# Reading the third maximum entry and the tail entry before the second half's denominators and exponential

## What was changed

ScalarE's third rise moves from behind both exponentials of the tile to between them. VectorE's read of the third entry and its tail reduction move from behind the second half's denominator addition to ahead of it. TensorE's and GpSimd's lists stay as they are.

```diff
@@ block.scalar
                             exp(p + 1, h)
                         if h == 0:
                             keep_rise(p + 1, second)
-                    keep_rise(p + 1, third)
+                            keep_rise(p + 1, third)
@@ block.vector
                     larger(p + 1, second)
+                    larger(p + 1, third)
+                    work = side_work(p, t)
+                    if work is not None and work[0] == "tail":
+                        reduce_last(p + 1, work[2])
                     gather(p, 2 * t + 1)
                     if t == 4 * CHUNKS and p + 1 < PAIRS:
                         shift_by(p + 1)
-                    larger(p + 1, third)
-                    work = side_work(p, t)
                     if work is not None:
-                        if work[0] == "tail":
-                            reduce_last(p + 1, work[2])
                         if work[0] == "sums":
                             take_sums(p - 1)
```

## What the kernel has to compute

```python
x = x + _L0_xattn_ref(...)      # one head, 6404 keys
x = x + _L0_ffn_ref(...)        # 8 experts
x = x + _L1_xattn_ref(_layernorm(x, axis=-1), ctx_1024, ...)
x = x + _L1_ffn_ref(...)

# _L1_xattn_ref: 16 heads of 64, 1024 queries, 6404 keys, all float32
q = (xn @ w_q).reshape(B, SQ, NUM_HEADS, DIM_HEAD)
k, v = jnp.split(context @ w_kv, 2, axis=-1)
...
scores = jnp.einsum('bqhd,bkhd->bhqk', q * SCALE, k)
attn = jax.nn.softmax(scores, axis=-1)
out = jnp.einsum('bhqk,bkhd->bqhd', attn, v).reshape(B, SQ, INNER)
return (out @ w_out + b_out) * jnp.tanh(gate[0])
```

## The kernel as it stood

| What | Value |
|---|---|
| median of three runs | 2542.11 us (2539.94 to 2542.33) |
| profiled execution | 2540.7 us, span 2538.7 us |
| TensorE matmuls | busy 2377.9 us, 94% of the span |
| VectorE | busy 1803.9 us, 71% |
| ScalarE | busy 1483.1 us, 58% |
| GpSimd | busy 1058.3 us, 42% |
| exponential (ScalarE, L1266) | 816 instructions, mean 1022 ns |
| denominator addition (VectorE, L1374) | 800 instructions, mean 1071 ns |
| maximum read (VectorE, L1350) | 672 instructions, mean 688 ns |
| rise (ScalarE, L1276) | 672 instructions, mean 598 ns |

### Its profile

How to read it: one execution, slowest core, us unless ns; L and a number is a source line. 1 busy time by engine, 2 the same in 40 slices (tenths; PEclk the granted TensorE clock), 3 DMA queues, 4 the chain that set the end, 5 groups by cost and what they waited for, 6 DMA issues and landing times. The chain is left out here.

```text
span 2538.7 us, 37457 instructions
## 1 busy us (share of the span) xinstructions
PE 2377.9 (94%) x12584; PEld 1238.0 (49%) x12584; DVE 1803.9 (71%) x2926; ACT 1483.1 (58%) x2007; POOL 1058.3 (42%) x925
## 2 busy tenths in 40 slices
PE   5899896799999999999999999999999999999996
PEld 3566596233544444444444444444444444444444
DVE  7533424786787787787787787878787878786563
ACT  0234232244777677767766776777676767765551
POOL 0000013400544554555454455445554545456880
PEclk7899898899999999999999999999999999999998
DMA  1000111244000000000000000000000000000002
GB/s 66 0 0 0 43 35 36 100 175 152 13 14 16 15 25 14 16 16 23 13 16 13 26 14 16 22 18 12 18 22 17 11 18 22 18 11 26 22 7 83
DMA packets 81742, 74.88 MB, mean 29 GB/s; under 512 B 4856, under 2 KB 65048, under 8 KB 81184
## 3 DMA queue, kind: packets, MB, share of 16 engines
q1 hardware_dynamic: 81568, 72.67, 8.6%
HBM read 41.71 MB, written 30.95 MB: 29 GB/s over the span
## 5 line engine op out<-in xcount | busy, mean ns | idle before, releaser
L1105 POOL TENSOR_TENSOR den<-den,p_ring 128x416 f32<-128x416 f32 (+1 forms) x800 | 970.7, 1216 | 846.8 <-ACT p_ring L1266 846.8
L1266 ACT ACTIVATE p_ring<-banks_d 128x1024 f32<-128x1024 f32 (+1 forms) x816 | 827.6, 1022 | 140.5 <-PE banks_d L1126 112.0
L1374 DVE TENSOR_TENSOR den<-den,p_ring 128x608 f32<-128x608 f32 (+1 forms) x800 | 852.6, 1071 | 40.6 <-ACT p_ring L1266 36.2
L1140 PE MATMUL banks_d<-p_ring,v 128*64 128x512 f32 (+1 forms) x3264 | 828.1, 611 | 0.0
L1350 DVE CUSTOM_DVE_ANT_0 rise<-banks_d,rise 128x512 f32<-128x512 f32 x672 | 462.3, 688 | 258.9 <-PE banks_d L1163 258.1
L1276 ACT ACTIVATE rise<-banks_d 128x512 f32<-128x512 f32 x672 | 401.7, 598 | 258.1 <-PE banks_d L1163 258.1
L1126 PE MATMUL banks_d<-q,kk 64*128 64x512 f32 x3264 | 540.2, 403 | 0.0
L1126 PEld LDWEIGHTS banks_d<-q,kk 64*128 64x128 f32 x3264 | 310.6, 186 | 89.4 <-ACT p_ring L1266 28.4
L1140 PEld LDWEIGHTS banks_d<-p_ring,v 128*64 128x64 f32 (+1 forms) x3264 | 183.2, 135 | 325.3 <-issue 240.3
L1163 PE MATMUL banks_d<-ahead,q 64*128 64x512 f32 x1344 | 308.3, 442 | 28.8 <-DVE maxbuf L1350 21.0
L1126 PE MATMUL banks_d<-q,kl 64*128 64x512 f32 x1632 | 334.2, 393 | 0.0
(11 more groups left out here) (219 smaller groups left out, 1863.6 us busy)
## 6 DMA issues: line engine op xcount, KB each, us to landing
v_scratch<-v_stage SPq DMA_DIRECT2D x100, 256.0 KB, 2.0
v<-v_scratch SPq DMA_DIRECT2D x96, 256.0 KB
o_scratch<-o_raw SPq DMA_DIRECT2D x8, 512.0 KB, 4.0
o_all<-o_scratch SPq DMA_DIRECT2D x8, 512.0 KB, 7.8
up<-in_c_fc SPq DMA_DIRECT2D x8, 256.0 KB, 2.7
down<-in_c_proj SPq DMA_DIRECT2D x8, 256.0 KB, 3.1
ctxT<-in_ctxT SPq DMA_DIRECT2D x1, 1602.0 KB, 11.9
ctxT<-in_ctxT SPq DMA_DIRECT2D x1, 1600.0 KB, 8.4
```

What stands on the lines that cost most here:

```text
L1105: pool.tensor_tensor(acc, acc, new, ALU.add).then_inc(den_pool, 1)
L1140: last = pe.matmul(o_banks[rows, h, :], v[0:keys, ci % VRING, t % 4, rows], p_ring[0:keys, G % RING, head * BANK:(head + 1) * BANK], start ...
L1266: act.activation(p_ring[0:keys, G % RING, :].rearrange("p (b n) -> p b n", b=2), s_banks[0:keys, 2 * h:2 * h + 2, :], ACT.Exp, scale=scale ...
L1374: dve.tensor_tensor(acc, acc, new, ALU.add).then_inc(den_vector, 1)
```

## A guess before measuring

The prediction took TensorE to set the pace, waiting on VectorE's release of the two auxiliary banks. 41.0 us of waits less about 2 us for leftovers gave 2542.1 - 39 = 2503 us, range 2496 to 2520 us.

## On the chip

The kernel now needs 1.1% less time.

The changed kernel takes 2511.43 us (median of 4 runs, 2509.19 to 2514.94) against 2541.03 us for the kernel before (4 runs): 29.6 us less, ratio 0.9885 with a 95% interval of 0.987 to 0.990. The prediction was 2503 us, within 2496 to 2520.

A forecast was written before the change was run, and what follows sets the result against it.

The forecast's parts named there:

- What bounds the kernel: Second attention layer: TensorE sets the pace, busy 94% of the span, held up by the release of the two auxiliary banks.
- the 41.0 us of recorded waits: TensorE's idle time on VectorE's reads: 21.0 us in 84 third-entry tiles, 17.5 + 2.5 us in 56 tail tiles.
- the exponential put off on ScalarE: Second half's exponential starts about 1504.85 instead of 1503.40, ends near 1505.87, about 0.2 us before the next scores' weight load.
- ScalarE's part of the change is a price: The price lies on ScalarE: the second half's exponential stands behind the third entry's rise, delayed by 1.45 us.
- strongest way to the slower side: Delayed exponential pushes scores and later reads back 0.6 us in 84 tiles: 50 us against 41, about 2551 us; slower 0.03.
- leftovers: Waits on the delayed exponential reappearing before the next tile's second-half scores in a few tiles at most, about 2 us.
- only moves into time in which VectorE was idle: VectorE's denominator addition, placed behind the read or tail reduction, has its input long ready and fills idle time; no work added.

## Review

### Why the prediction was right on the direction and 8 us too low

The main cause of the 29.6 us gain is that VectorE no longer makes TensorE wait for the two auxiliary PSUM banks. In the kernel before, a denominator addition of 1.29 us ran ahead of VectorE's read of the third maximum entry, and one of 1.26 to 1.29 us ahead of its tail reduction; TensorE, busy 94% of the span, stood idle 21.0 us in 84 tiles and 20.0 us in 56. After the change 1.0 us of those waits is left in the trace, in 6 tiles. By the tiles' start times the third entries are worth 24.3 us and the tails 17.7 us. With the third entry alone read early the kernel took 2517.9 us and with the tail reduction alone 2530.7 us, against 2541.2 us for the kernel before in those runs.

Point by point:

- **What bounds the kernel, and the size of the waits: right, with some luck in the sum.** The forecast took the 41.0 us of recorded waits as the gain. The tiles' start times show 42.0 us, but the parts differ more than the sum: 24.3 us for 21.0 us of waits on the third entry, 17.7 us for 20.0 us on the tail reduction.
- **That the exponential put off on ScalarE would be in time: right.** The forecast was that the exponential would start about 1.45 us later and that the scores that need it would still have 0.2 us to spare. In one tile read from each trace it started 0.40 us ahead of the third entry's matmul before and 1.04 us behind it after, 1.44 us later, and it ended 0.18 us ahead of the weight load of the scores that need it; over the whole kernel no matmul of the scores waits for it, and the weight loads' idle time behind exponentials is 29.2 us against 28.4 us.
- **That ScalarE's part of the change is a price: wrong.** The forecast put the whole price of the change there, and based its strongest way to the slower side on it. With ScalarE's move undone and VectorE's kept the kernel took 2517.5 us, 6 us more than with it, not less. Put off, the exponential also puts off GpSimd's addition, and VectorE's addition then runs alone in 0.79 us; with the exponential early it runs beside GpSimd's and takes 1.25 us.
- **That leftovers cost about 2 us: this is the step that failed.** The mechanism of the gain was right, and this term of the sum was mis-sized: 11.1 us came back. The 2 us stood for waits on that exponential, and none appeared; for VectorE the forecast put nothing, by the sentence that the addition "only moves into time in which VectorE was idle". That holds inside a pair and fails at three places where VectorE itself sets the time:
  - At a pair's end (7.1 us). There VectorE computes the next pair's shifts (four instructions, 3.96 us), then catches up with additions, then splits the keys for which TensorE waits. TensorE now gets there 0.3 us earlier, VectorE doesn't, and that part is lost in all seven pairs. In six of them 0.8 us more is lost: VectorE's addition now begins 0.16 us behind GpSimd's instead of 0.16 us ahead, and takes 1.65 us instead of 0.78 us. With GpSimd's additions of that tile cut to one column, the step to the next pair became 0.87 us shorter in each of the seven and the kernel took 2505.6 us. With the old order on VectorE in only the last tail tile of each pair, the loss of 7.1 us went to 0.0 us, for 2.2 us of gain given up.
  - Early in six pairs, once in each (2.6 us). The third entry's addition, now behind the read, and a reciprocal of 0.95 us behind it stand ahead of the next read. With the four reciprocals moved from behind tiles 2, 3, 4 and 5 to behind tiles 3, 4, 5 and 7, this loss was gone (-0.1 us).
  - Between the first scores of tile 45 and those of tile 46 (1.4 us). This loss comes with the tail move (0.0 us with the third entry alone, 2.3 us with the tail alone). TensorE's key projection is shorter there, 260 columns instead of 512; that it leaves VectorE less time to catch up was not tried and is only argued.

The sum by what was measured: 42.0 - 7.1 - 2.6 - 1.4 = 30.9 us, against 29.6 us between the medians. The forecast of 41.0 - 2 = 39 us was 9.4 us too high. The range of 2496 to 2520 us held the time by its width alone: nothing in the forecast named the three places where time came back.

On the collision itself the trace shows a wait rather than a slower addition. In the changed kernel VectorE began 405 of its additions while one of GpSimd's was under way. In 404 of them it ended 0.64 to 0.66 us after GpSimd's had ended, however much of that was left; the other 395 additions took 0.77 to 0.80 us. At the step to the fifth pair GpSimd's first addition ends at 1554.25 us and VectorE's at 1554.91. The addition that held up the third entry in the kernel before fits too: GpSimd's ended at 1504.16 and VectorE's at 1504.81, so about 0.5 of its 1.29 us was such a wait. Whether taking that collision away, with the order left as it was, would have been enough was not tried. The Trainium skill says in "SBUF — State Buffer", section "Who interferes with whom", that a VectorE instruction with two SBUF inputs contends with a GpSimd instruction that reads SBUF, and that issue order decides which of them blocks. This case's trace agrees: 0.78 us when VectorE is first, 1.65 us when GpSimd is.

### What to carry to other kernels

A wait of the bounding engine that the trace attributes to one releaser, the same in every tile, was here a fair measure of the gain when what caused it was moved away: 24.3 us for 21.0 us, and 17.7 us for 20.0 us. A wait that only became shorter was not: with the third entry alone read early, the recorded waits on the tail reduction fell by 6.4 us and the time there by 1.7 us. What comes back is found in the tiles that differ from the rest (ends of a pass, tiles with extra work), so read each of those before fixing the sum. When the order on one engine changes, ask which of VectorE's and GpSimd's additions will now start first, since 0.16 us either way doubled one of them here. An order that pays in seven tail tiles of a pair can cost in the eighth: the last tile before a stretch that another engine bounds may do better with the old one.

### What the runs showed of the hardware that was not expected

- A GpSimd addition on 4 partitions was no shorter than one on 128: in the changed kernel the 16 of 4x416 took 1429 ns on average, waits for VectorE included, and the 784 of 128x416 took 1182 ns, while those of 4x1 took 331 ns. The shortest of either in any of these traces is about 1.06 us. Here few rows did not make it short, and few columns did.
- Of two additions that started 0.16 us apart, the order decided which was long: VectorE's took 0.78 us with GpSimd's pair at 3.13 us, or 1.65 us with GpSimd's pair at 2.72 us.
- The part of the kernel that no variant touches took 629.6 us in the kernel before and 638.8 us in the kernel with moved reciprocals. The mean granted clock in its stretch from 450 to 600 us was 0.95 of full speed (2.4 GHz) in the changed kernel and 0.90 in that one, with TensorE busy for 138.4 and 135.7 of the 150 us. A difference of a few us between whole times of single runs says little here; the intervals between tiles, where the clock was full, repeated to 0.03 us.
